# Leaving out the dummy multiplications around three transposes and in the tail of attention, in a four-layer hybrid block on one core

## The chip, the core and the metric

The kernel runs on one core of a Trainium2 chip. The metric is the device time of one launch in microseconds (us). TensorE (PE in the profile) does the matrix products and the transposes, VectorE (DVE), ScalarE (ACT) and GpSimd (POOL) do the elementwise work, SyncE (SP) starts the DMAs. TensorE has a granted clock, which the profile gives as a share: 1.00 is 2.4 GHz, 0.50 is 1.2 GHz.

## The reference, cut to what matters

The input is x with 16 batches of 256 tokens and 128 channels. Four layers follow one another, each adding to x what it makes of the normalised x:

```python
x = x + attn_a(_layernorm(x), ...)   # layer A: 16 heads of 8 channels, windows of 128 down to 4, gates, projection
x = x + ffn(_layernorm(x), ...)      # layer B: 16 experts of width 64, 4 of them chosen, and one shared of width 128
x = x + attn_b(_layernorm(x), ...)   # layer C: 16 heads of 64 channels, a state updated chunk by chunk
x = x + ffn(_layernorm(x), ...)      # layer D: as B, the same weights

def _layernorm(x, eps=1e-05):
    m = mean(x); v = var(x)          # over the 128 channels
    return (x - m) / sqrt(v + eps)

def ffn(x):
    scores = sigmoid(x @ gate_w.T)   # then the choice of 2 groups and 4 experts: cw, 16 weights per token
    act = silu(x @ Wg.T) * (x @ Wu.T)            # per expert
    y = sum over experts of cw * (act @ Wd.T)    # and the shared expert without cw
```

## The kernel before, in words

The 16 batches are worked on as eight pairs, one after the other. A pair has 512 tokens, held as four chunks of 128 rows. For each pair the layers A, B, C, D run in that order. Each engine has its own program, written by hand; semaphores alone tie them together, and within an engine the order is the order of the code. Nothing is scheduled by a planner.

Between two layers stands a normalisation. VectorE takes the statistics of the chunks (L1167, L1170), ScalarE the square root (L968), VectorE writes the normalised rows xn (L1178), TensorE transposes each chunk into PSUM (L574, and L576 a second time into another bank), ScalarE copies the one to xnT (L971), VectorE splits the other into two parts (L1218, L1219). Only then can TensorE go on: in B and D with the logits of the gate (L727) and then the nine blocks of the up projection, each of six products of 512 columns (`by_parts`, L589 to L591, twice per block).

In B all four chunks are transposed there. In D (l == AFTER_C) the first three were transposed at the end of layer C, and only the last is left. For A of all but the first pair the transposes lie inside the D of the pair before, and for C there are other products in their place; these two have no dummies.

The dummies are the calls of `keep_clock` (L548): a product of a bf16 identity with 512 columns of a constant, into a PSUM bank that the next real product overwrites. No result is read. They stand in three places:

- `layer_norm`, ahead of the transposes (L565): 6 before the very first layer, 13 before each B, 8 before each D.
- `layer_norm`, behind the transposes (L567): 3 each time.
- `attention`, between the last weighted sums and the output projection (L716): 5, while the projection (L720) waits for the gated values from VectorE (L1276).

In a pair these are 13 + 3, 8 + 3 and 5, so 32; over eight pairs 256, and with 6 + 3 at the start 265.

In the FFN, `up(k)` may run two blocks ahead: it waits for block k-2 to be taken out of PSUM by ScalarE (`sg_ready`, L1018) and VectorE (`t_done`, L1412). `down(0)` (L752) comes after two blocks and waits for the first such product. On VectorE these products (`gate`) are put between the steps of the expert choice (`route`).

Of the kernel before, what the change touches and what calls it, by code (L numbers as in the profile page):

```python
# [84 lines left out]
def hybrid_block(nc, t, out, layers="ABCD"):  # L85

    def sb(name, shape, dt=fp32):
        return nc.alloc_sbuf_tensor(name, shape, dt).ap()
# [5 lines left out]
    ident, identb = sb("ident", [P, P]), sb("identb", [P, P], bf16)  # L94
    sum8 = sb("sum8", [P, P])
    band, bandT = sb("band", [P, QC], bf16), sb("bandT", [P, QC], bf16)
# [97 lines left out]
    PS = nc.alloc_psum_tensor("PS", [P, 8, 512], fp32).ap()  # L194
# [69 lines left out]
    def parted(n):  # L264

        return sum(len(dst.shape) == 3 for _, dst in fills[:n])
# [18 lines left out]
    with nc.Block() as block:  # L285
        @block.sync
        def _(sp):
            for dst, src in raws:
                sp.dma_start(dst, src).then_inc(ld_raw, 16)
            sp.wait_ge(cleared, 1)  # L290
            with nc.allow_non_contiguous_dma(reason="gamma and beta by column"):
                for dst, src in ttts[TTT_ACT:]:
                    sp.dma_start(dst, src).then_inc(ld_ttt, 16)

            sp.wait_ge(rows_ready, 1)
            for n in range(3):
                sp.dma_start(gbe3[n:n + 1, :], rowsb[n][0:1, :]).then_inc(ld_rows, 16)
            sp.wait_ge(ld_rows, 48)
# [191 lines left out]
    AFTER_C = layers.index("C") + 1  # L490
# [28 lines left out]
    def at(name, count):  # L519

        return count + turn[0] * PER_PAIR[name]
# [9 lines left out]
    with nc.Block() as block:  # L531
# [13 lines left out]

        @block.tensor
        def _(pe):
            def keep_clock(bank, times):  # L548

                for _ in range(times):  # L550
                    pe.matmul(PS[:, bank, :], identb, band[:, 0:512], start=True, stop=True)  # L551

            def layer_norm(l):
                if not l and turn[0]:
                    pe.wait_ge(S["xnT_ready"], at("xnT_ready", 1))
                    return
                if layers[l] == "C":
                    states_start(0)
                    states_start(1)
                    pe.wait_ge(S["x_new"], at("x_new", l))  # L560
                    bias_start(0)
                    transposes(l, range(CHUNKS)).then_inc(S["xnT_ps"], 1)
                    bias_start(1)
                else:
                    keep_clock(4, (8 if l == AFTER_C else 13) if l else 6)  # L565
                    transposes(l, range(CHUNKS - 1 if l == AFTER_C else 0, CHUNKS)).then_inc(S["xnT_ps"], 1)
                    keep_clock(4, 3)  # L567
                pe.wait_ge(S["xnT_ready"], at("xnT_ready", l + 1))

            def transposes(l, chunks):  # L570
                k = norm_bank(l)
                for c in chunks:
                    pe.wait_ge(S["xn_ready"], at("xn_ready", CHUNKS * l + c + 1))
                    last = pe.transpose(PS[:, k, c * P:(c + 1) * P], xn[:, c, :], ident)  # L574
                    if l:
                        last = pe.transpose(PS[:, k + 1, c * P:(c + 1) * P], xn[:, c, :], ident)  # L576
                return last

            def states_start(b):

                pe.matmul(PS[:, 4 + b, :], ident, w_packed.rearrange("p h d -> p (h d)"), start=True, stop=True)

            def bias_start(n):

                pe.matmul(PS[:, n, :], sum64, b_start[:, half(n)], start=True, stop=False)
# [13 lines left out]
            def attention():  # L599
# [79 lines left out]
                def weighted(b):  # L679

                    o = PS[:, 7 - b, 0:TOKENS]
                    for h in range(WIDE):
                        if h in (0, 2):
                            pe.wait_ge(S["probT_ready"], at("probT_ready", 2 * b + 1 + h // 2))
                        own = h * P if h < 4 else 3 * 512
                        old = 512 + h * TOKENS if h < 4 else 3 * 512 + P
                        pe.matmul(o, v_wide[:, 2 * b, h * P:(h + 1) * P], probT[:, old:old + TOKENS],
                                  start=(h == 0), stop=(h == WIDE - 1), skip_group_check=True)
                        last = pe.matmul(o[:, P:TOKENS], v_wide[:, 2 * b + 1, h * P:(h + 1) * P], probT[:, own:own + P],
                                         start=False, stop=(h == WIDE - 1), skip_group_check=True)  # L690
                    last.then_inc(S["pv_ps"], 1)
# [21 lines left out]
                    last = pe.transpose(PS[:, 4, c * P:(c + 1) * P], gexp[:, c * CH:(c + 1) * CH], ident)  # L713
                last.then_inc(S["gT_ps"], 1)
                weighted(1)
                keep_clock(0, 5)  # L716
                for k in range(2):
                    pe.wait_ge(S["gated"], at("gated", 2 + k))
                    for c in (2 * k, 2 * k + 1):
# [218 lines left out]
            for i in range(PAIRS):  # L938
                turn[0] = i
                for l, L in enumerate(layers):  # L940
                    layer_norm(l)
                    if L == "A":
                        attention()
                    elif L == "C":
                        ttt()
                    else:
                        ffn(ffn_no[l])
# [690 lines left out]
```

## Time and profile before

| | us |
|---|---|
| runs | 1591.12, 1596.23, 1598.66 |
| median | 1596.23 |
| the profiled execution | 1594.21 |
| its span | 1592.2 |
| PE busy | 1433.7 (90%) |
| DVE busy | 1166.8 (73%) |
| ACT busy | 689.3 (43%) |
| POOL busy | 441.3 (28%) |

The span is the time from the first instruction to the last; 2.0 us of the profiled execution lie around it. The mean granted clock over the span is 0.976. A product of f32 is carried out as two matmul records, so a row that the program has four times shows as x8 in the timeline. A row's duration includes the way through the array: products that follow one another closely overlap, and the distance of their starts is what each costs.

### The profile page before, as it was taken

The numbers are of one execution on the slowest core, as the hardware profiler recorded it, in microseconds if no ns is written. First come the engines' busy times: TensorE is split into PE (matmuls) and PEld (weight loads), VectorE is DVE, ScalarE is ACT, GpSimd is POOL, SyncE is SP. The second block draws the span as 40 slices with busy tenths as digits, with TensorE's granted clock in tenths as the row PEclk, the third lists the DMA queues.
The fourth block names the chain that finished last, engine by engine and source line by source line (L and its number), as shares of the span: only waits on it lengthen the run. The fifth ranks groups of instructions, "written<-read, shape, count | busy, mean of one in ns | idle before, by whom it ended". The sixth has DMA issues, their size and how long they took to land.

```text
span 1592.2 us, 27089 instructions
## 1 busy us (share of the span) xinstructions
PE 1433.7 (90%) x10389; PEld 969.2 (61%) x10389; DVE 1166.8 (73%) x3100; ACT 689.3 (43%) x1255; POOL 441.3 (28%) x692
## 2 busy tenths in 40 slices
PE   3489989999899998899998998989989999899998
PEld 2256665666666666566665666666665666666665
DVE  2777876869767796767767787676866779666785
ACT  3234543345433553336543455334543355432652
POOL 2120442125230351304412044112422025130351
PEclk9699999999999999999999999999999999999999
DMA  7000000000000000000000000000000000000000
GB/s 202 7 1 1 2 8 7 1 1 2 8 8 1 1 2 7 7 1 1 2 14 1 1 1 8 8 1 1 1 8 8 1 1 2 8 7 1 2 2 7
DMA packets 21583, 13.95 MB, mean 9 GB/s; under 512 B 8352, under 2 KB 20304, under 8 KB 21456
## 3 DMA queue, kind: packets, MB, share of 16 engines
q1 hardware_dynamic: 17136, 7.30, 1.8%
q10 hardware_dynamic: 3808, 3.46, 0.7%
q8 instruction: 82, 1.34, 0.3%
q0 software_dynamic: 512, 1.48, 0.3%
q14 instruction: 45, 0.37, 0.1%
HBM read 10.13 MB, written 2.10 MB: 8 GB/s over the span
## 4 chain that ended last, share of the span: by engine, by line
PE 71%; DVE 18%; ACT 3%; POOL 2%; issue 2%; DMA 0%; SPq 0%; POOLq 0%; DVEq 0%
PE PS L752 10%; PE PS L589 9%; PE PS L831 7%; PE PS L591 6%; PE PS L590 6%; PE PS L826 6%; PE PS L882 4%; PE PS L551 3%; PE PS L861 2%; PE PS L743 2%; PE PS L871 2%; PE PS L810 2%; DVE region L1269 2%; POOL region L1543 2%; DVE region L1252 1%
## 5 line engine op out<-in xcount | busy, mean ns | idle before, releaser
L752 PE MATMUL PS<-wdT,region 128*128 128x128 f32 x1152 | 163.7, 286 | 18.9 <-DVE region L1412 9.9
L752 PEld LDWEIGHTS PS<-wdT,region 128*128 128x128 f32 x1152 | 138.7, 191 | 55.5 <-DVE region L1420 20.6
L1018 ACT ACTIVATE region<-PS 128x512 f32<-128x512 f32 x144 | 86.3, 599 | 146.8 <-PE PS L591 146.7
L831 PEld LDWEIGHTS PS<-Wst,region 128*64 128x64 f32 x1792 | 95.5, 136 | 84.9 <-issue 42.5
L1420 DVE TENSOR_TENSOR region<-region,PS 128x512 f32<-128x512 f32 x128 | 88.0, 687 | 63.2 <-PE PS L743 63.2
L831 PE MATMUL PS<-Wst,region 128*64 128x128 f32 x1792 | 122.6, 279 | 0.0
L1579 POOL TENSOR_TENSOR region<-region,s 128x512 f32<-128x512 f32 x64 | 66.8, 1044 | 196.7 <-DVE s L1487 196.7
L1054 ACT ACTIVATE region<-PS 128x512 f32<-128x512 f32 x128 | 76.5, 598 | 99.0 <-PE PS L831 98.9
L1412 DVE TENSOR_TENSOR region<-region,PS 128x512 f32<-128x512 f32 x144 | 98.0, 680 | 28.4 <-ACT region L1018 27.1
L1449 DVE TENSOR_REDUCE var<-region 128x8 f32<-128x512 f32 x128 | 86.9, 679 | 41.8 <-ACT region L1054 41.8
L826 PE MATMUL PS<-Est,sum 128*128 128x512 f32 x224 | 115.2, 596 | 0.0
L1048 ACT ACTIVATE Wst<-PS 64x512 f32<-64x512 f32 x128 | 75.9, 593 | 45.6 <-PE PS L861 42.8
L1589 POOL TENSOR_TENSOR Est<-Est,region 128x512 f32<-128x512 f32 x64 | 82.0, 1281 | 40.5 <-DVE region L1500 40.5
L882 PE MATMUL PS<-wo,outT 128*128 128x128 f32 x512 | 76.3, 296 | 11.7 <-ACT outT L1038 11.7
L1038 ACT ACTIVATE region<-PS 128x512 f32<-128x512 f32 x128 | 75.7, 598 | 25.7 <-PE PS L591 19.5
L551 PE MATMUL PS<-band,identb 128*128 128x512 bf16 x265 | 78.3, 443 | 7.5 <-PEq L463 7.5
L968 ACT ACTIVATE std<-mv,eps_ln 128x4 f32<-128x4 f32 (+1 forms) x24 | 7.2, 298 | 177.6 <-DVE mv L1170 177.6
L1569 POOL TENSOR_TENSOR x<-x,beo_rep 128x512 f32<-128x512 f32 x8 | 10.2, 1270 | 257.4 <-DVE xn L1178 257.4
L882 PEld LDWEIGHTS PS<-wo,outT 128*128 128x128 f32 x512 | 67.0, 204 | 18.7 <-ACT outT L1038 15.9
L1595 POOL TENSOR_TENSOR region<-x,xn 128x512 f32<-128x512 f32 x16 | 20.3, 1269 | 200.5 <-DVE xn L1178 200.5
L1530 POOL TENSOR_TENSOR region<-x,bproj_rep 128x512 f32<-128x512 f32 x8 | 10.1, 1265 | 218.8 <-DMA out<-region 214.9
L1543 POOL TENSOR_TENSOR region<-region 128x256 f32<-128x256 f32 x64 | 45.7, 744 | 84.8 <-ACT region L993 84.8
(310 smaller groups left out, 3592.7 us busy)
## 6 DMA issues: line engine op xcount, KB each, us to landing
x<-L_attn_a_x SPq DMA_DIRECT2D x16, 128.0 KB, 2.7
out<-region SPq DMA_DIRECT2D x16, 128.0 KB, 2.4
region<-L_attn_b_wq ACTq DMA_DIRECT2D x1, 512.0 KB, 5.1
region<-L_ffn_Wg SPq DMA_DIRECT2D x1, 512.0 KB, 6.3
region<-L_ffn_Wu SPq DMA_DIRECT2D x1, 512.0 KB, 15.6
region<-L_attn_b_wk ACTq DMA_DIRECT2D x1, 512.0 KB, 8.6
region<-L_ffn_Wd SPq DMA_DIRECT2D x1, 512.0 KB, 21.7
region<-L_attn_b_wv ACTq DMA_DIRECT2D x1, 512.0 KB, 11.4
```

The source lines that it names most:

```text
L551: pe.matmul(PS[:, bank, :], identb, band[:, 0:512], start=True, stop=True)
L589: pe.matmul(o, lhs[:, 0], rhs[:, 0], start=start, stop=False)
L590: pe.matmul(o, lhs[:, 1], rhs[:, 0], start=False, stop=False)
L591: return pe.matmul(o, lhs[:, 0], rhs[:, 1], start=False, stop=True)
L752: last = pe.matmul(PS[:, 0, c * P:(c + 1) * P], hid[k][:, c * P:(c + 1) * P], wdT[:, order[k], :], start=(k == 0 and c == 0), stop=(k == B ...
L826: pe.matmul(o, sum64, Est[:, half(n)], start=True, stop=False, skip_group_check=True)
L831: last = pe.matmul(o[b * CHUNK:(b + 1) * CHUNK, h * P:(h + 1) * P], xT[:, hp, a:a + CHUNK], Wst[:, b, hp, :], start=False, stop=True, skip ...
L882: last = pe.matmul(o[:, 0:CH], outT[:, h, :], wo[:, h, :], start=(h == k and not first and n != LAST), stop=(h == k + 3 and n != LAST - 1))
L1018: act.activation(sg[k % 3], PS[:, 2 + k % 2, :], ACT.Silu).then_inc(S["sg_ready"], 1)
L1412: dve.tensor_tensor(hid[k], sg[k % 3], PS[:, 4 + k % 2, :], ALU.mult).then_inc(S["t_done"], 1)
L1420: dve.tensor_tensor(hid[k], hid[k], PS[:, 6 + k % 2, :], ALU.mult).then_inc(S["hid_ready"], 1)
L1449: dve.reduce_sum(col(dst, n), heads(src), AX.X).then_inc(S[ready], 1)
```

## The change

The helper and its three calls go. Nothing else is changed, and no other instruction changes its place among those that are left.

```diff
         @block.tensor
         def _(pe):
-            def keep_clock(bank, times):
-
-                for _ in range(times):
-                    pe.matmul(PS[:, bank, :], identb, band[:, 0:512], start=True, stop=True)
-
             def layer_norm(l):
...
                 else:
-                    keep_clock(4, (8 if l == AFTER_C else 13) if l else 6)
                     transposes(l, range(CHUNKS - 1 if l == AFTER_C else 0, CHUNKS)).then_inc(S["xnT_ps"], 1)
-                    keep_clock(4, 3)
                 pe.wait_ge(S["xnT_ready"], at("xnT_ready", l + 1))
...
                 last.then_inc(S["gT_ps"], 1)
                 weighted(1)
-                keep_clock(0, 5)
                 for k in range(2):
                     pe.wait_ge(S["gated"], at("gated", 2 + k))
```

Only TensorE's program moves. Its order from the end of attention to the FFN of layer B is, before (L689 the last weighted sum, L720 the output projection, L574 and L576 the transposes, L727 the gate's logits, L589 the first product of the up projection):

```order
L689 MATMUL PS<-region 128x128
L551 MATMUL PS<-band,identb 128x512 x5
L720 MATMUL PS<-wproj,region 128x128 x4
L551 MATMUL PS<-band,identb 128x512 x13
L574 MATMUL PS<-ident,xn 128x128
L576 MATMUL PS<-ident,xn 128x128
...
L551 MATMUL PS<-band,identb 128x512 x3
L727 MATMUL PS<-gateT,xnT 128x16 x4
L589 MATMUL PS<-xnT,wgT 128x512
```

The same place of TensorE's program now, where the lines have moved up by seven or eight in the text:

```order
L682 MATMUL PS<-region 128x128
L712 MATMUL PS<-wproj,region 128x128 x4
L567 MATMUL PS<-ident,xn 128x128
L569 MATMUL PS<-ident,xn 128x128
...
L719 MATMUL PS<-gateT,xnT 128x16 x4
L582 MATMUL PS<-xnT,wgT 128x512
```

The 21 dummies of this place are gone; the projection, the transposes and the logits follow one another with only their waits between them.

TensorE's order from the end of layer C to the FFN of layer D is, before (L871 the last transposes of C, L882 its last output product):

```order
L871 MATMUL PS<-ident,region 128x128 x4
L882 MATMUL PS<-wo,outT 128x128 x4
L551 MATMUL PS<-band,identb 128x512 x8
L574 MATMUL PS<-ident,xn 128x128
L576 MATMUL PS<-ident,xn 128x128
L551 MATMUL PS<-band,identb 128x512 x3
L727 MATMUL PS<-gateT,xnT 128x16 x4
L589 MATMUL PS<-xnT,wgT 128x512
```

And now:

```order
L863 MATMUL PS<-ident,region 128x128 x4
L874 MATMUL PS<-wo,outT 128x128 x4
L567 MATMUL PS<-ident,xn 128x128
L569 MATMUL PS<-ident,xn 128x128
L719 MATMUL PS<-gateT,xnT 128x16 x4
L582 MATMUL PS<-xnT,wgT 128x512
```

Here 11 dummies are gone, and the two transposes of the last chunk stand between the output of C and the logits.

## Rows read from the trace of the kernel before

**Rows 1.** Page, section 1: busy us, share of the span, instructions.
```profile
PE 1433.7 (90%) x10389; PEld 969.2 (61%) x10389; DVE 1166.8 (73%) x3100; ACT 689.3 (43%) x1255; POOL 441.3 (28%) x692
```

**Rows 2.** Page, section 4, the chain that ended last: shares by line.
```profile
PE PS L752 10%; PE PS L589 9%; PE PS L831 7%; PE PS L591 6%; PE PS L590 6%; PE PS L826 6%; PE PS L882 4%; PE PS L551 3%; PE PS L861 2%; PE PS L743 2%; PE PS L871 2%; PE PS L810 2%; DVE region L1269 2%; POOL region L1543 2%; DVE region L1252 1%
```

**Rows 3.** Stretches of PE: us, busy (instructions), granted clock, DMA share, GB/s.
```profile
105.00:115.00 10.00, 7.69 (x35) 0.83 0.01 2
294.00:304.00 10.00, 7.65 (x45) 1.00 0.01 2
406.00:420.00 14.00, 10.99 (x98) 1.00 0.02 5
595.00:609.00 14.00, 11.43 (x70) 0.76 0.01 2
786.00:800.00 14.00, 10.90 (x80) 0.88 0.00 1
```

**Rows 4.** Timeline of PE, second pair, end of A into B: start, us, instruction, idle.
```profile
293.31 1.24 PE L551 MATMUL PS<-band,identb 128*128 128x512 bf16 x5
...
297.58 0.71 PE L720 MATMUL PS<-wproj,region 128*128 128x128 f32 x4 [0.92 <-DVE region L1276]
298.12 2.97 PE L551 MATMUL PS<-band,identb 128*128 128x512 bf16 x13
300.93 0.27 PE L574 MATMUL PS<-ident,xn 128*128 128x128 f32 x1
...
301.80 0.81 PE L551 MATMUL PS<-band,identb 128*128 128x512 bf16 x3
302.65 1.06 PE L727 MATMUL PS<-gateT,xnT 128*128 128x16 f32 x8
303.57 0.48 PE L589 MATMUL PS<-xnT,wgT 128*128 128x512 f32 x1
...
306.81 1.16 PE L752 MATMUL PS<-wdT,region 128*128 128x128 f32 x8 [0.18 <-DVE region L1412]
```

**Rows 5.** Timeline of all engines, the same place: the normalised rows and ScalarE's copy.
```profile
300.26 1.12 DVE L1178 TENSOR_SCALAR xn<-x,mv,rstd 128x128 f32<-128x128 f32 x4
...
302.00 0.60 ACT L971 ACTIVATE xnT<-PS 128x512 f32<-128x512 f32 x1 [0.47 <-PE PS L576]
```

**Rows 6.** Timeline of PE, fifth pair, end of A into B.
```profile
866.14 0.71 PE L720 MATMUL PS<-wproj,region 128*128 128x128 f32 x4 [0.92 <-DVE region L1276]
866.69 4.66 PE L551 MATMUL PS<-band,identb 128*128 128x512 bf16 x13
...
872.91 1.07 PE L727 MATMUL PS<-gateT,xnT 128*128 128x16 f32 x8
```

**Rows 7.** Timeline of PE, second pair, end of C into D.
```profile
410.79 0.33 PE L574 MATMUL PS<-ident,xn 128*128 128x128 f32 x1 [1.88 <-DVE xn L1178]
...
414.98 1.89 PE L551 MATMUL PS<-band,identb 128*128 128x512 bf16 x8
416.98 0.33 PE L574 MATMUL PS<-ident,xn 128*128 128x128 f32 x1
...
418.40 1.07 PE L727 MATMUL PS<-gateT,xnT 128*128 128x16 f32 x8 [0.33 <-ACT xnT L971]
419.31 0.47 PE L589 MATMUL PS<-xnT,wgT 128*128 128x512 f32 x1
...
423.52 1.16 PE L752 MATMUL PS<-wdT,region 128*128 128x128 f32 x8 [1.16 <-DVE region L1412]
```

**Rows 8.** Timeline of PE, third pair, end of C into D.
```profile
599.55 0.33 PE L574 MATMUL PS<-ident,xn 128*128 128x128 f32 x1 [1.88 <-DVE xn L1178]
...
605.72 2.80 PE L551 MATMUL PS<-band,identb 128*128 128x512 bf16 x8
...
614.31 1.16 PE L752 MATMUL PS<-wdT,region 128*128 128x128 f32 x8 [0.92 <-DVE region L1412]
```

**Rows 9.** Timeline of PE, the first layer's start.
```profile
67.31 2.72 PE L551 MATMUL PS<-band,identb 128*128 128x512 bf16 x6 [7.54 <-PEq L463]
70.06 1.24 PE L574 MATMUL PS<-ident,xn 128*128 128x128 f32 x4
```

**Rows 10.** Waits of PE: line, releaser: us in total, times, longest.
```profile
PE PS L752 <- DVE region L1412: 9.9, 16, 1.2
```

## The prediction

> **What bounds the kernel now.** I read the busy shares first. TensorE is busy for 90% of the span, VectorE for 73% [rows 1]. The chain that ended last says the same by line: its biggest shares are TensorE's products of the FFN and of layer C, and L551, the dummies, have 3% of it, some 48 us of 1592 [rows 2]. The reader is to see in this that the dummies aren't simply filling: in part they are what the next thing waits for. So their removal gives something back, and the question is what it takes.
>
> For that I read the granted clock at the sixteen places where a normalisation stands between A and B or C and D [rows 3]. Into B the ten microseconds around the place have 0.83 in seven of eight pairs, which is 10 x 0.17 x 2 = 3.4 us at the 1.2 GHz level, and 1.00 in one, the second pair. Into D the fourteen microseconds have 1.00 in four pairs, 0.76 in three (6.8 us at 1.2 GHz) and 0.88 in one (3.4 us). Even with the dummies TensorE thus falls to the low level at eleven of sixteen places. What it did before each fall into B is the same: the weighted sums of attention had ended, five dummies and two sets of four projections were all it had in some five microseconds [rows 4]. It rose again during the thirteen dummies.
>
> Then I read the timeline of one place that kept the full clock (second pair) and one that didn't (fifth pair), measured from the start of the second set of projections, L720. In the second pair the thirteen dummies take 2.97 us, the logits L727 start 5.07 us after L720 and the up projection L589 5.99 us after it [rows 4]. In the fifth the dummies take 4.66 us and L727 starts 6.77 us after [rows 6]. A fall in front of B costs 1.70 us today, and all of it is paid by dummies: from L727 on the work runs at full clock. In front of D the same comparison goes from the first transpose L574 to `down(0)`, L752: 12.73 us in the second pair [rows 7], 14.76 in the third [rows 8], so 2.03 us for a fall there. In the pair with 0.88 I take it as 1.3, between nothing and 2.03.
>
> **The change part by part.** All sums are against the profiled execution, 1594.21 us, of which 1592.2 are the span; it lies 2.0 under the median of the runs.
>
> *The price of the low clock.* Six dummies at the start take 2.72 us [rows 9], thirteen at full clock 2.97 [rows 4]: 0.45 against 0.23 each. I reckon all TensorE work at twice its time when the clock is low. No product of the up projection is shown at the low level; that it costs double there is an estimate from the dummies, which have the same 512 columns.
>
> *Before and behind the transposes of B (13 + 3) and in attention (5).* What goes: the thirteen stand between L720 and the transposes. The first normalised chunk is ready about a quarter of 1.12 us after 300.26, so at 300.54 [rows 5], and L574 starts at 300.93 [rows 4]. At full clock the dummies delay the transposes by 0.39 us, and in a pair with a fall by 0.39 + 1.70. The three behind are covered by ScalarE's copy, which ends at 302.60 [rows 5], while they end at 302.61: nothing is won by them.
>
> What comes: with the dummies gone, TensorE has from the last weighted sum to L589, about ten microseconds, only eight projections, eight transposes and the logits. That is less than at any place of [rows 3], and at the seven that fell the low level came before the thirteen were through. I expect the fall in all eight pairs, and nothing to raise the clock before the FFN. Then, from L720 as zero: the chunk is ready at 2.96, or some 0.5 later if the projections are slow too; I take 0.2. Eight transposes, 0.87 us at full clock (300.93 to 301.80), take 1.74, to 4.9. From their end to L727 0.85 us pass, the copy among them: 5.75. The logits take 0.92 (302.65 to 303.57), doubled 1.84: L589 starts at 7.6. At full clock it is 5.99, so 1.6 are lost; with the delays I left small, 1.4 to 2.0. That is about what a fall costs today (1.70): the early start of the transposes is eaten by their slowness.
>
> *The FFN behind B.* This is the step that decides. The up projection would start at the low level, which it never does today. How long it stays there is bounded by the rows: at 866.69 the dummies set in and 13 x 0.23 = 2.97 became 4.66, so 1.7 us of work were lost in 3.4 us at the low level, and TensorE was back within 4.66 us of steady work; the longest low stretch behind the set-up is 6.8 us. I take 4.3 us of FFN at the low clock, between 2.6 and 6.8. Half of it is lost, 2.15 us. Part is covered: L752 waits for VectorE today, 9.9 us in 16 times [rows 10], that is 0.18 in front of B's first one [rows 4], and the two-blocks-ahead waits in the same loop are small. I take 0.4 as covered, so 1.75 lost (0.9 to 3.4).
>
> Sum for B: against a pair without a fall 1.6 + 1.75 = 3.35 us, eight times 26.8. Today's seven falls, 7 x 1.70 = 11.9, no longer exist as such. Net +14.9.
>
> *D (8 + 3).* In a pair without a fall the eight dummies end at 416.87 and L574 starts at 416.98 [rows 7]: the transposes wait for xn anyway, and the three behind lie under the copy, for which L727 still waits 0.33 us. Nothing is won. Without the eight TensorE has from 414.98 to 419.31 only two transposes and the logits; I expect the fall somewhere in there. The logits then take 0.8 more, and L589 starts at 0.8 beyond 8.52 after the first L574. Two blocks need some 3.0 us at full clock (the two in front of L752 in [rows 4], 303.57 to 306.63). With 4.3 us at the low clock they do 2.15, the rest 0.85 follows at full clock: 8.52 + 0.8 + 4.3 + 0.85 = 14.5, against 12.73 today, where 1.16 of the wait for VectorE is idle [rows 7] and is already used up in this. That is +1.7 in four pairs, and I take 1.5, as in some the fall comes late enough for the logits. In the four pairs that fall today, the fall begins before the eight dummies (in the third pair they take 2.80, 0.35 each, so they stand in its end [rows 8]); its 2.03 stay, and the low clock lasts into the FFN, for which I take +1.1 more. Sum: 4 x 1.5 + 4 x 1.1 = +10.4.
>
> *The first layer (6 + 3).* The transposes start at 70.06 [rows 9], 0.03 us after the six dummies end, and by the profile they wait for xn. The low level that holds there would last longer, into the first attention: between 0 and 3.4 us lost, I take 1.
>
> Sum: 14.9 + 10.4 + 1.0 = 26.3 us, so 1594.2 + 26.3 = 1620.5, and I forecast 1620. On the median's basis it would be 1622.5.
>
> *A rule weighed.* The rows show what a microsecond of low clock costs: 1.70 us for 3.4 in front of B, where TensorE had dummies throughout, but 2.03 for 6.8 in front of D, where it waited in between [rows 3, 6, 8]. The Trainium skill ("TensorE: Matmul & The Clock Gate", section Terms) prices throttled time as a whole: the loss is about that time multiplied by one minus the granted share, here a half. By it the eleven falls of today cost (7 x 3.4 + 3 x 6.8 + 3.4) / 2 = 23.8 us, and by the rows 11.9 + 6.1 + 1.3 = 19.3; into B the trace agrees with it, into D it doesn't.
>
> **The rivals.**
> 1. *The low clock stays hidden.* If VectorE's and ScalarE's work between the blocks carries the FFN, the slow blocks cost nothing, and only the late L589 counts: 8 x 1.6 - 11.9 = +0.9 for B, about 0 for D with its 1.16 us of idle, 1 at the start: 1596. For it: the waits at L752. Against: they are 9.9 us in all, 0.6 at each of the sixteen places [rows 10], and TensorE has 90% [rows 1].
> 2. *The clock holds without the dummies* (the other side). The mechanism is that real work alone keeps the level, so that the dummies only stand in the way. Its place is in front of B: the transposes start 0.39 us earlier in eight pairs, and the 1.70 us in seven go: 1594.2 - 3.1 - 11.9 = 1579. It decides from the point where fewer than about half of the places fall. For it: the fall comes at eleven places in spite of the dummies. Against: it always rose under dummies, and what is left is sparser.
> 3. *Every slow microsecond counts half.* If the fall comes at each place early and nothing covers it, B is low from about L720's first set to 4.3 us into the FFN, some 12.5 us, and D 6.5: 8 x 19 / 2 = 76 us, less today's 23.8: 1594 + 52 = 1646. This is the rule named above, worked out with rows. Against: most of that time TensorE waits for VectorE and ScalarE, whose speed doesn't change.
>
> **How the numbers follow.** The forecast has 0.72, with its own range of 1606 to 1634 from the bounds: B's FFN at 0.9 or 3.4 moves the sum by -6.8 or +13.2, and both ends at once in D are unlikely. Rival 1 has 0.13, rival 2 0.08, rival 3 0.07. The range reaches down to rival 1 and up a little beyond the forecast's: 1597 to 1640. A change under 0.5% (8 us) is about what a measurement of this kernel can't tell from none: below 1588 is faster, above 1604 slower. Faster is rival 2, 0.08. Same is rival 1 and the forecast's lowest part, 0.15. Slower is the rest, 0.77.
>
> **What would show it.** In the changed kernel's trace the sixteen stretches of [rows 3] should all show a clock well under 1.00, and the first L589 to L591 (then L582 to L584) of B and D some 0.43 us apart in place of 0.23. L589 should start 7.4 to 8.0 us after the second L720, and `down(0)` in D about 14.5 us after the first L574 where no early fall comes. If the clock is 1.00 at half of the places, rival 2 is at work. If the blocks are 0.43 apart and the end of the FFN is no later, it is rival 1. The forecast would be most wrong through the length of the low stretch in the FFN, which no row shows.

## The result, and the profile after

The changed kernel takes 1610.85 us (median; 1608.98 to 1612.26) against 1595.78 us of before (1591.12 to 1598.66), four runs each. The ratio is 1.0096 with a 95% interval of 1.007 to 1.0123: about 15 us slower. The profiled executions are 1612.26 and 1594.21 us, with spans of 1610.5 and 1592.2 us, so the two traces that are compared below lie 18.3 us apart, more than the medians: the profiled execution after is the slowest of its four.

The page after, section 1 (busy us, share of the span, instructions) and section 4 (shares of the chain that ended last, by line), as in [rows 1, 2]:

```profile
PE 1407.9 (87%) x10124; PEld 978.5 (61%) x10124; DVE 1167.1 (72%) x3100; ACT 687.5 (43%) x1255; POOL 441.3 (27%) x692
...
PE PS L582 10%; PE PS L744 9%; PE PS L583 8%; PE PS L584 8%; PE PS L823 7%; PE PS L818 6%; PE PS L874 4%; PE PS L853 2%; PE PS L735 2%; PE PS L863 2%; PE PS L802 2%; DVE region L1261 2%; PE PS L719 2%; POOL region L1535 2%; PE PS L567 1%
```

TensorE has 265 matmuls and 26 us less, and the kernel is longer. The dummies' 3% are gone from the chain. The up projection (L582 to L584, before L589 to L591) has grown from 21% of it to 26%, the logits L719 are new in it with 2%. The same products take longer.

The granted clock at the places of [rows 3], with wider stretches where the low level now lasts longer (us, PE busy and instructions, granted clock, DMA share, GB/s):

```profile
105.00:119.00 14.00, 7.55 (x33) 0.69 0.00 0
300.00:315.30 15.30, 11.09 (x38) 0.55 0.00 1
309.80:315.20 5.40, 5.40 (x14) 0.50 0.00 0
605.00:623.00 18.00, 12.62 (x107) 0.91 0.06 16
797.00:815.00 18.00, 12.77 (x77) 0.67 0.06 15
```

The first row is B of the first pair, the second B of the second: in 15.3 us the clock is low for 15.3 x 0.45 x 2 = 13.8. The granted clock's own record has 13.65 us of 1.2 GHz at B in seven pairs and 10.24 in the first, where before it had 3.4 in seven and none in one. The third row is what matters: the first 5.4 us of the up projection, TensorE busy without a pause, all at 0.50. Into D (the last two rows, third and fourth pair) all eight pairs fall as well, for 3.4 to 13.6 us in all.

The timeline of TensorE at B of the second pair, to be laid beside [rows 4]:

```profile
301.86 1.22 PE L712 MATMUL PS<-wproj,region 128*128 128x128 f32 x4 [0.92 <-DVE region L1268]
305.46 0.47 PE L567 MATMUL PS<-ident,xn 128*128 128x128 f32 x1 [2.37 <-DVE xn L1170]
...
308.11 1.89 PE L719 MATMUL PS<-gateT,xnT 128*128 128x16 f32 x8 [0.69 <-ACT xnT L963]
309.84 0.77 PE L582 MATMUL PS<-xnT,wgT 128*128 128x512 f32 x1
310.41 0.63 PE L583 MATMUL PS<-xnT,wgT 128*128 128x512 f32 x1
310.83 0.63 PE L584 MATMUL PS<-xnT,wgT 128*128 128x512 f32 x1
...
315.10 1.09 PE L744 MATMUL PS<-wdT,region 128*128 128x128 f32 x8
315.95 0.48 PE L582 MATMUL PS<-xnT,wgT 128*128 128x512 f32 x1
```

From the second projections to the first block it is 7.98 us (5.99 before), to the first down projection 13.24 (9.23 before). L583 and L584 stand 0.42 us apart, against some 0.23 at full clock. The granted clock rises at 315.17 us, as L744 begins, so the last row is at full clock again. Before L744 no wait is left.

### The profile page after: what moved, and what is told of

Same layout as the page of the kernel before. It is cut to its first block, busy times and chain, and to the rows that moved or that the text cites. A ratio compares the mean times of both kernels' runs of the same rounds, so it can differ in the third digit from the quotient of the medians.

```text
span 1610.5 us, 26559 instructions
## 1 busy us (share of the span) xinstructions
PE 1407.9 (87%) x10124; PEld 978.5 (61%) x10124; DVE 1167.1 (72%) x3100; ACT 687.5 (43%) x1255; POOL 441.3 (27%) x692
## 4 chain that ended last, share of the span: by engine, by line
PE 73%; DVE 16%; ACT 4%; POOL 2%; issue 2%; DMA 0%; SPq 0%; DVEq 0%; POOLq 0%
PE PS L582 10%; PE PS L744 9%; PE PS L583 8%; PE PS L584 8%; PE PS L823 7%; PE PS L818 6%; PE PS L874 4%; PE PS L853 2%; PE PS L735 2%; PE PS L863 2%; PE PS L802 2%; DVE region L1261 2%; PE PS L719 2%; POOL region L1535 2%; PE PS L567 1%
## 5 line engine op out<-in xcount | busy, mean ns | idle before, releaser
L744 PE MATMUL PS<-wdT,region 128*128 128x128 f32 x1152 | 162.5, 285 | 9.0 <-DVE region L1412 9.0
L744 PEld LDWEIGHTS PS<-wdT,region 128*128 128x128 f32 x1152 | 140.0, 191 | 41.5 <-DVE region L1412 20.6
L1412 DVE TENSOR_TENSOR region<-region,PS 128x512 f32<-128x512 f32 x128 | 88.0, 687 | 63.2 <-PE PS L735 63.2
L1404 DVE TENSOR_TENSOR region<-region,PS 128x512 f32<-128x512 f32 x144 | 98.4, 683 | 43.8 <-ACT region L1010 42.1
L567 PE MATMUL PS<-ident,xn 128*128 128x128 f32 x100 | 33.7, 365 | 62.6 <-DVE xn L1170 62.6
L1561 POOL TENSOR_TENSOR x<-x,beo_rep 128x512 f32<-128x512 f32 x8 | 10.2, 1270 | 272.9 <-DVE xn L1170 272.9
L874 PE MATMUL PS<-wo,outT 128*128 128x128 f32 x512 | 72.9, 287 | 11.7 <-ACT outT L1030 11.7
L582 PE MATMUL PS<-xnT,wgT 128*128 128x512 f32 x144 | 74.2, 515 | 2.6
L874 PEld LDWEIGHTS PS<-wo,outT 128*128 128x128 f32 x512 | 64.1, 196 | 18.3 <-ACT outT L1030 15.6
## 6 DMA issues: line engine op xcount, KB each, us to landing
region<-L_ffn_Wu SPq DMA_DIRECT2D x1, 512.0 KB, 14.9
```

The costliest lines, as they stand in the source:

```text
L582: pe.matmul(o, lhs[:, 0], rhs[:, 0], start=start, stop=False)
L744: last = pe.matmul(PS[:, 0, c * P:(c + 1) * P], hid[k][:, c * P:(c + 1) * P], wdT[:, order[k], :], start=(k == 0 and c == 0), stop=(k == B ...
L874: last = pe.matmul(o[:, 0:CH], outT[:, h, :], wo[:, h, :], start=(h == k and not first and n != LAST), stop=(h == k + 3 and n != LAST - 1))
L1404: dve.tensor_tensor(hid[k], sg[k % 3], PS[:, 4 + k % 2, :], ALU.mult).then_inc(S["t_done"], 1)
L1412: dve.tensor_tensor(hid[k], hid[k], PS[:, 6 + k % 2, :], ALU.mult).then_inc(S["hid_ready"], 1)
```

## The experiments

Four kernels each leave out one part of the dummies and keep the rest. A fall in front of D is called early below when it comes at the end of layer C, a microsecond or so behind the first transposes, and late when it comes after the output products of C, around the transposes of the last chunk. Where ends are compared "together", it is the sum over the eight pairs: for B from the first projection, for D from the first normalisation at the end of C, to the end of the FFN.

### e1: without those of B

```diff
-keep_clock(4, (8 if l == AFTER_C else 13) if l else 6)
+keep_clock(4, 6 if not l else 8 if l == AFTER_C else 0)
 transposes(...)
-keep_clock(4, 3)
+keep_clock(4, 3 if l != 1 else 0)
```

> Only the 13 ahead of and the 3 behind the transposes of layer B are left out; the 5 in attention, those of D and those of the first layer stay. Theory 1 (the loss of the change is the low clock reaching into the FFN of B): 12 to 19 us slower than before (+0.8 to +1.2%), all eight up projections of B start at 1.2 GHz, and the end of the FFN of B comes 38.0 to 39.6 us after the first output projection (35.6 in the pair without a fall before). Theory 2 (as predicted, B and D share the loss 15 to 10): 13 to 17 us slower too. Theory 3 (the five in attention matter as much as the thirteen): under 8 us slower.

1606.77 us against 1592.97; ratio 1.0087 (1.0066 to 1.0109), 13.8 us slower. B of the fifth pair, timeline of TensorE:

```profile
874.44 1.22 PE L720 MATMUL PS<-wproj,region 128*128 128x128 f32 x4 [0.92 <-DVE region L1276]
...
882.42 0.77 PE L589 MATMUL PS<-xnT,wgT 128*128 128x512 f32 x1
...
887.68 1.07 PE L752 MATMUL PS<-wdT,region 128*128 128x128 f32 x8
```

From the second projections it is 7.98 us to the first block and 13.24 to the first down projection, the same as in the second pair of the changed kernel. The last four pairs are alike in this; in the first four, where the low stretch is shorter (10.2 us in place of 13.7), it is 7.47 to 7.74 and 11.88 to 12.19. The end of B's FFN came 38.25 to 39.67 us after the first projection. The sixteen dummies of B alone thus cost nearly what all of them cost when left out. This bears out theory 1, and theory 3 falls. Theory 2 forecast the same time, so e1 doesn't speak against it.

### e2: without those of D

```diff
-keep_clock(4, (8 if l == AFTER_C else 13) if l else 6)
+keep_clock(4, 6 if not l else 0 if l == AFTER_C else 13)
 transposes(...)
-keep_clock(4, 3)
+keep_clock(4, 3 if l != AFTER_C else 0)
```

> Only the 8 ahead of and the 3 behind the transposes of layer D are left out. Theory 1 (the low clock in D is hidden by the wait of the first down projection for VectorE, L752): within 3 us of before, although D falls in all eight pairs; the first down projection comes at most 0.3 us later in pairs with a low stretch of 3.4 us. Theory 2 (as predicted: each fall in D costs 1.1 to 1.5 us more): 8 to 12 us slower.

1590.15 us against 1592.97; ratio 0.998 (0.9966 to 0.9993): no slower, a little faster. D of the third pair, timeline of TensorE:

```profile
605.10 0.33 PE L574 MATMUL PS<-ident,xn 128*128 128x128 f32 x1 [1.83 <-DVE xn L1178]
606.52 1.06 PE L727 MATMUL PS<-gateT,xnT 128*128 128x16 f32 x8 [0.98 <-ACT xnT L971]
607.43 0.64 PE L589 MATMUL PS<-xnT,wgT 128*128 128x512 f32 x1
...
611.86 1.05 PE L752 MATMUL PS<-wdT,region 128*128 128x128 f32 x8
```

Most of the two blocks run at the low level, 4.43 us from L589 to L752, and yet that is only 0.22 us more than the 4.21 of [rows 7]: the 1.16 us in which L752 waited for VectorE are now filled by slow products. Theory 2, the prediction's price for D, falls: in this trace the ends of D together are 2.9 us later than before and the ends of B 5.6 us earlier, as four of eight pairs fall in front of B and not seven. So in this execution D cost 2.9 us and not 8 to 12, and the falls missing in front of B more than made up for it. Why they are fewer there, the run doesn't tell.

### e3: without the five in attention

```diff
-                keep_clock(0, 5)
```

> Only the 5 in the tail of attention are left out. Theory 1 (they only put off the fall; the thirteen raise the clock again before the FFN): all eight pairs fall in front of B, earlier than before, so the second set of projections is slow in more pairs, 1 to 5 us slower, and the up projection of B runs at 2.4 GHz. Theory 2 (they do nothing, as they lie in a wait for VectorE): within 1 us. Theory 3 (without them the low stretch outlasts the thirteen and reaches the FFN): over 8 us slower.

1593.71 us against 1592.97; ratio 1.0008 (0.9994 to 1.0021), no measurable difference. Theory 3 falls. The time leaves theories 1 and 2 open; the trace bears out the mechanism of the first. All eight pairs fall, in two of them for 6.8 us, as in the second:

```profile
296.82 1.22 PE L719 MATMUL PS<-wproj,region 128*128 128x128 f32 x4 [0.92 <-DVE region L1275]
298.26 5.09 PE L551 MATMUL PS<-band,identb 128*128 128x512 bf16 x12 [0.22 <-issue]
303.19 0.27 PE L574 MATMUL PS<-ident,xn 128*128 128x128 f32 x1
```

The thirteen dummies run nearly all at the low level and put off the transposes until the clock is up: from the projections to the transposes 6.37 us, against 3.35 in [rows 4]. What this costs in B, the execution had back in D, with two early falls in place of four.

### e4: without the three behind

```diff
-                    keep_clock(4, 3)
```

> Only the 3 behind the transposes are left out, everywhere. Theory 1 (they lie under ScalarE's copy of the transposed rows and the clock is up again by then): within 2 us of before, no low stretch in an FFN. Theory 2 (they hold the clock between the transposes and the first block): falls at the FFN's start in several pairs, 4 us slower or more.

1595.65 us against 1592.97; ratio 1.0019 (1.0006 to 1.0032), 2.7 us slower. Neither theory has it whole: in B the up projection keeps the full clock (all eight pairs fall ahead of it, one more than before, 1.2 us together), but in D the up projection now starts at the low level in the pairs without an early fall, and the first down projection comes 0.2 us later there. The trace has five early falls in D, one more than before; all ends of D together are 2.0 us later.

### e5: the thirteen of B alone

The changed kernel with the first `keep_clock` back, for B and the first layer.

```diff
+keep_clock(4, 6 if not l else 0 if l == AFTER_C else 13)
 transposes(...)
```

> The changed kernel with the 13 ahead of the transposes of B (and the 6 of the first layer) put back; those in attention, in D and behind the transposes stay out. Theory 1 (the thirteen carry the whole effect, by raising the clock before the FFN of B): within 5 us of before; the up projection of B starts at 2.4 GHz in all eight pairs. Theory 2 (as predicted, D loses 10 us without its eight): 8 to 14 us slower than before.

1605.45 us against 1592.75; ratio 1.0076 (1.0061 to 1.0091), 12.7 us slower. Theory 1 as I put it falls, although its mechanism held: the up projection of B is at full clock in all eight pairs. But without the five, three pairs have 6.8 us of slow dummies and transposes (4.8 us over all of B against the trace before), and D ends 6.2 us later in all, with early falls in four pairs that are followed by a slow FFN. So the parts don't add up: leaving out D's dummies alone makes the kernel no slower (e2), but leaving them out with those of attention and the three behind costs 12.7 us. Put back alone, the thirteen regain only some 2.4 of the 15.1 us that the whole change cost. Theory 2 gave the right time by the wrong share of D.

### e6 and e7: more dummies where TensorE waits

In the trace before, the falls come in or close behind waits of TensorE ahead of the places where the dummies stand: in front of B in its wait for the second projections or up to 0.8 us behind it, in front of D 1.0 to 1.4 us behind its wait of 1.9 us for the first normalised rows. e6 fills those in attention, e7 those at the end of layer C.

```diff
 # e6
-                keep_clock(0, 5)
+                keep_clock(0, 11)
                 for k in range(2):
+                    if k:
+                        keep_clock(0, 4)
                     pe.wait_ge(S["gated"], at("gated", 2 + k))
...
-keep_clock(4, (8 if l == AFTER_C else 13) if l else 6)
+keep_clock(4, (8 if l == AFTER_C else 11) if l else 6)
 # e7
+                keep_clock(4, 8)
                 transposes(AFTER_C, range(CHUNKS - 1))
                 output(LAST - 1, PS[:, 3, :])
                 transposed(LAST)
+                keep_clock(4, 3)
                 output(LAST, PS[:, 3, :]).then_inc(S["y_last"], 1)
```

> More dummies in the tail of attention: 11 in place of 5 ahead of the projections, 4 more between the two sets of projections, and 11 in place of 13 ahead of the transposes of B; all lie in time in which TensorE waits for VectorE. Theory 1 (the falls in front of B come from the sparse tail, and each costs 1.7 us of slow dummies): no pair falls in front of B, the end of its FFN comes 35.2 to 35.7 us after the first projection in all eight, 10 to 14 us faster than before. Theory 2 (the falls come anyway): within 3 us.

1577.64 us against 1592.75; ratio 0.9901 (0.9887 to 0.9914), 15 us faster. No pair falls in front of B, and the end of its FFN comes 35.5 us after the first projection in all eight. Theory 1 is borne out, by a little more than the 10 to 14 us that it gave; three early falls are left in D, where the trace of before has four.

> 8 more dummies at the end of layer C, in the 1.9 us in which TensorE waits for the first normalised rows, and 3 in its wait for ScalarE's copy before the last output product. Theory 1 (the four early falls in front of D come from these waits and cost 1.3 to 2.1 us each): no early falls, the FFN of D ends 40.1 to 40.6 us after the square root of the first three chunks in all pairs, 5 to 8 us faster. Theory 2 (they delay the transposes they stand before, or the falls stay): no faster.

1579.86 us against 1592.75; ratio 0.9907 (0.9892 to 0.9921), 13 us faster, more than theory 1 gave. No early fall is left in D, its FFN ends 40.55 to 40.57 us after the square root in seven pairs and 40.13 in the last. The rest came in B, unlooked for: only four of eight pairs fall there, before seven.

### e8: both

> Both additions of dummies together. Theory 1: behind the set-up the clock is 1.00 to the end, 15 to 21 us faster than before (some 1574 us). Theory 2 (each fall avoided at one place turns up at the other): under 8 us faster.

1573.18 us (1572.74 to 1573.4) against 1592.75; ratio 0.9872 (0.9859 to 0.9886): the fastest kernel of this study, 1.3% under the one before. The 19.6 us lie in theory 1's range, and theory 2 falls. The granted clock from 80 us to the end of the last FFN, and TensorE at B of the second pair:

```profile
80.00:1565.00 1485.00, 1415.29 (x10386) 1.00 0.01 4
```

```profile
294.01 1.03 PE L551 MATMUL PS<-band,identb 128*128 128x512 bf16 x4
295.09 0.71 PE L722 MATMUL PS<-wproj,region 128*128 128x128 f32 x4
295.64 2.54 PE L551 MATMUL PS<-band,identb 128*128 128x512 bf16 x11
298.18 0.33 PE L574 MATMUL PS<-ident,xn 128*128 128x128 f32 x1
```

The projections have no wait behind their dummies any more, and yet start when they did, 1.63 us after the first set: the added dummies lie wholly in the time of VectorE's work. Eleven instead of thirteen let the transposes start 3.09 us after L722, 0.26 sooner than in [rows 4].

### e9 to e11: the price of each part without falls from elsewhere

Each is e8 without one part: e9 without the 8 and 3 of D, e10 without the 11 and 3 of B, e11 without the three behind.

```diff
 # e9
+keep_clock(4, 6 if not l else 0 if l == AFTER_C else 11)
+keep_clock(4, 3 if l != AFTER_C else 0)     # behind the transposes
 # e10
+keep_clock(4, 6 if not l else 8 if l == AFTER_C else 0)
+keep_clock(4, 3 if l != 1 else 0)           # behind the transposes
 # e11: nothing behind the transposes
```

> The kernel with more dummies in both places, without the 8 ahead of and the 3 behind the transposes of D: no early falls, so the price of the low clock in D stands by itself, eight times. Its end is measured 40.57 us after the square root of the first three chunks in seven pairs of the kernel with both additions. Theory 1 (the low clock in D is mostly hidden by the wait of the first down projection for VectorE): the first down projection 0.1 to 0.9 us later, 1 to 7 us slower than with both, so 1574 to 1580 us. Theory 2 (1.5 us a pair, as predicted): 12 us slower than with both, 1585 us or more.

1578.73 us, 5.5 us over e8, within theory 1's range and under half of theory 2's. All eight pairs fall in D, none early. Two of them, the second and the third pair, in the timeline of TensorE (the last chunk's transpose, the first block, the first down projection):

```profile
415.50 0.48 PE L574 MATMUL PS<-ident,xn 128*128 128x128 f32 x1 [1.84 <-DVE xn L1182]
...
418.64 0.77 PE L589 MATMUL PS<-xnT,wgT 128*128 128x512 f32 x1
...
423.13 1.05 PE L754 MATMUL PS<-wdT,region 128*128 128x128 f32 x8
```

```profile
603.43 0.33 PE L574 MATMUL PS<-ident,xn 128*128 128x128 f32 x1 [1.84 <-DVE xn L1182]
...
605.76 0.48 PE L589 MATMUL PS<-xnT,wgT 128*128 128x512 f32 x1
...
610.19 1.05 PE L754 MATMUL PS<-wdT,region 128*128 128x128 f32 x8
```

From the last chunk's transpose to the down projection it is 7.63 and 6.76 us; in [rows 7] it is 6.54. The end of the FFN moves by 1.0 to 1.2 us in the five pairs with 6.8 us of low clock and by 0.1 in the three with 3.4: 5.6 us together, which is the 5.5 of the medians.

> The kernel with more dummies in both places, without the 11 ahead of and the 3 behind the transposes of B (the 11 and 4 in attention stay). Theory 1 (what costs in B is the low clock in the up projection): the end of the FFN of B 37.5 to 39.6 us after the first projection in place of 35.5, 16 to 30 us slower than with both, some 1589 to 1603 us. Theory 2 (with a denser tail of attention the clock holds up to the FFN): within 5 us of the kernel with both.

1596.16 us, 23 us over e8. The end of B's FFN comes 36.8 to 39.3 us after the first projection, against 35.5. Theory 2 falls: a dense tail of attention isn't enough, as from the projections to the FFN TensorE has only transposes and logits. This is what leaving out B's dummies costs by itself, 2.9 us a pair.

> The kernel with more dummies in both places, without the 3 behind the transposes anywhere. Theory 1 (they only bridge to the FFN of D, where the cover hides the low clock): within 2 us of the kernel with both. Theory 2 (they cost what they take, 0.65 us at sixteen places): up to 10 us faster than it.

1574.31 us, 1.1 over e8: within theory 1's 2 us, and theory 2 falls. In three pairs D starts its FFN at the low level and loses 0.1 us by it.

### e12: the changed kernel once more

> The changed kernel once more, for one look at whether the places of the early falls in front of D are a property of the kernel or of the execution. Theory 1 (of the execution): another number or other pairs than the first and the fourth, and a time that differs by some 2 us for each early fall more or less. Theory 2 (of the kernel): the first and the fourth pair again, within 1 us of 1610.5. Under both: all eight pairs at 1.2 GHz in the up projection of B.

1608.99 us, span 1607.2. B is as in the first trace of this kernel: the clock is low for 13.65 us in seven pairs and for 10.24 in the first. D has one early fall, in the first pair; in the profiled execution above it had two, in the first and the fourth. The fourth pair's D is, in the one and the other, the stretch

```profile
797.00:815.00 18.00, 12.77 (x77) 0.67 0.06 15
```

which stands above, and here

```profile
795.00:813.00 18.00, 12.52 (x108) 0.91 0.05 15
```

Its FFN ends 2.7 us sooner, and all D together 3.7 us sooner, while the spans differ by 3.3. So the number of early falls differs between two executions of the same kernel, as theory 1 has it. They don't show that the kernel has no part in it, and e7 has none at all.

## Why the prediction was right, and where a step missed

The direction held, and in B the mechanism; the forecast of 1620 was some 9 us too high, and the excess stands in D. By the profiled spans it foretold +26.3 and +18.3 was found. The terms, summed over the pairs, in the two traces (B from the first projection and D from the first transpose to the end of the FFN; the first layer from its transposes to the first projection of attention):

| | forecast | trace |
|---|---|---|
| B, eight pairs | +14.9 | +17.2 |
| D, eight pairs | +10.4 | +0.6 |
| first layer | +1.0 | +2.2 |

The set-up ahead of the first layer's transposes is 1.3 us shorter in the trace after (they start at 68.78 us, before at 70.06). In the traces of the experiments whose kernels have the six dummies it varies as much, from 68.6 to 70.2.

*B.* The fall came in all eight pairs and nothing raised the clock before the FFN, as forecast. L582 starts 7.98 us after the second projections in seven pairs and 7.47 in the first, foretold 7.4 to 8.0 with 7.6 as the value taken; the projections were slow in all pairs but the first, which adds the 0.5 of which I had taken 0.2. The slow part of the FFN is 4.5 to 5.3 us in seven pairs and 3.6 in the first, where I took 4.3; its loss is 1.7 us on average, taken 1.75. e1 and e10 show that B's dummies carry this: leaving them out alone costs 13.8 us, and 23 us where nothing else falls. They don't carry it by themselves: put back without the others they keep B's FFN at full clock, and the kernel is still 12.7 us slower (e5).

*D.* This is the term that was mis-sized, in two steps. The first is "That is +1.7 in four pairs, and I take 1.5". The sum did use up the 1.16 us of L752's wait, but it charged 4.3 us of low clock in the FFN and slow logits in every pair. The six pairs without an early fall have 2.9 to 3.4 us of it in the FFN, and only two of them slow logits. In the trace after, D of the third pair shows what a late fall does:

```profile
610.53 0.33 PE L567 MATMUL PS<-ident,xn 128*128 128x128 f32 x1 [1.88 <-DVE xn L1170]
...
616.72 0.33 PE L567 MATMUL PS<-ident,xn 128*128 128x128 f32 x1 [1.83 <-DVE xn L1170]
...
618.13 1.17 PE L719 MATMUL PS<-gateT,xnT 128*128 128x16 f32 x8 [0.98 <-ACT xnT L963]
619.15 0.78 PE L582 MATMUL PS<-xnT,wgT 128*128 128x512 f32 x1
...
623.48 1.15 PE L744 MATMUL PS<-wdT,region 128*128 128x128 f32 x8
```

The logits run at full clock but for their last 0.2 us, the low stretch lies in the first blocks, and from the first L567 to L744 it is 12.95 us against 12.73 of [rows 7]. Four pairs are like this (3.4 us low), two have 6.8 us low and +0.9. e9 gives the mean without other falls: 0.7 us a pair, half of what I took. The cover is VectorE's expert choice, which TensorE's clock doesn't touch: in the pair of [rows 7] ScalarE has its part of the first block ready at 421.64 us, but VectorE is at the choice until it starts L1412 at 422.79, and L752 waits for that. The waits of PE show how far the cover was used up:

```profile
PE PS L567 <- DVE xn L1170: 62.6, 33, 10.3
...
PE PS L744 <- DVE region L1412: 9.0, 16, 0.6
```

L752's 9.9 us for L1412 [rows 10] have no row after (L1404 is that line now); what is left are the 9.0 for the later product. The 62.6 at the transposes were 18.7 before: the dummies' time there is now idle (10.3 of it at the first layer).

The second step is "its 2.03 stay". The four early falls didn't stay: there are two after, and one in e12. Three pairs that fell early before (third, sixth, seventh) end D 1.75 to 1.90 us sooner after, and this gives back 5.5 of the 6.1 us by which the other five are later. That the forecast was missed by these 5.5 us more is chance as far as the runs show: e12 has another number of early falls in the same kernel, and what sets it in an execution, and whether the change has a part in it, stays open. e7 shows only that dummies in the two waits of layer C take the early falls away.

*The first layer.* The transposes start some 0.4 us behind VectorE's first write of xn in both traces (69.66 and 70.06 before, 68.37 and 68.78 after), so the dummies hadn't held them. The first products ran slow, as forecast: the four rows of L596 take 2.07 us, where before (L603 there) they took 1.09. The loss was twice what I took:

```profile
68.78 1.24 PE L567 MATMUL PS<-ident,xn 128*128 128x128 f32 x4 [10.28 <-DVE xn L1170]
70.70 2.07 PE L596 MATMUL PS<-xnT,wtwice 128*128 128x256 f32 x4 [0.69 <-ACT xnT L949]
```

*The rivals.* The first (the low clock stays hidden) is right for D's shorter stretches and wrong for B, where the wait was 0.18 us. The second (the clock holds without the dummies) is excluded: no place held. The third (every slow microsecond counts half) had the length of the low clock right and its price wrong: behind the set-up the granted clock is low for 157 us in the eight pairs, where 8 x 19 = 152 stood in it, and for 48 before. Half of the 109 us more would be 55, and 18.3 were measured. The reason given against it, that TensorE waits for most of that time, isn't what the trace shows: TensorE is idle for 37 of the 157 us (3 of 48 before). The rest of the difference is slow work that fell into a wait, as in D, or into the time that dummies had taken; the runs don't give the two separately. The Trainium skill ("TensorE: Matmul & The Clock Gate", section Terms) prices throttled time in this way, as that time multiplied by one minus the granted share; this trace doesn't agree with it.

## What to carry to other kernels

What a low clock costs isn't its length but how much of it meets TensorE work that nothing covers: here 1.5 to 2.0 us of late start and on average 1.7 us of slow blocks in each B, and 0.1 us for 3.4 us of low clock in D, where the next product had to wait for VectorE anyway. A dummy belongs into the wait in or just behind which the clock falls, sized to end before the real work is ready, rather than behind it: behind the fall it runs slow itself and holds the transposes up (1.7 us a pair), ahead of it it costs nothing (e8, 1.3% faster than before). Where several such places follow one another, parts left out one by one don't add up (e2, e5): take the whole away, then test each part against a version that has no falls.

## What was not expected of the hardware

A low stretch could become much longer than any behind the set-up before: 13.65 us in seven pairs, where TensorE had between the projections and the FFN only transposes and logits; the longest before was 6.8. The same program has a different number of early falls from one execution to the next (two and one, e12), with 3.3 us between the spans. The kernel before varies likewise: of the 29 runs of it beside e1 to e4 the two fastest (1587.32 and 1589.35 us) have a mean granted clock of 0.982, the slowest (1598.00) one of 0.972. And the kernel in which no fall is left has the closest times of all, 1572.74 to 1573.4 us in four runs, where the kernel before has 1589.31 to 1596.99 beside it.
